# Group statistics from one TensorE product in place of two, in a fused two-block convolution kernel

## What was changed

VectorE spreads each partition's mean over four columns, one for each block (zero in the other three), by a new constant mask, beside its mean and its variance. One product with `average` then gives every partition a quarter of each of its channel's four block means, their mean and the mean of the variances. VectorE forms the four offsets, sums a quarter of their squares with an accumulating operation, and adds the mean variance and epsilon. The second product, its two semaphores and VectorE's `variance` go; one `keep_warm` product between the two in the setup goes as well, and in the setup VectorE waits for the constants before its own statistic.

```diff
-            def column_mean(rhs, dst, after, b, done):
+            def column_mean(i, after, b, done):
                 pe.wait_ge(after, per(b, 1, 1))
-                nc.tensor.matmul(dst, const("average"), rhs, start=True, stop=True).then_inc(done, 1)
+                nc.tensor.matmul(ps_own, const("average"), own[i][:], start=True, stop=True).then_inc(done, 1)
...
                 pe.wait_ge(consts_in, 16)
-                column_mean(own[0][:, 0:1], ps_mean, x_own, 0, x_mean)
-                keep_warm(1)
-                column_mean(spread[0][:], ps_var, x_spread, 0, x_var)
+                column_mean(0, x_own, 0, x_mean)
                 keep_warm(2)
...
                 if ahead:
-                    column_mean(own[0][:, 0:1], ps_mean, x_own, t + 1, x_mean)
+                    column_mean(0, x_own, t + 1, x_mean)
                 fill(1)
...
-                if ahead:
-                    column_mean(spread[0][:], ps_var, x_spread, t + 1, x_var)
                 fill(2)
...
-                    column_mean(own[1][:, 0:1], ps_mean, y_own, t, y_mean)
+                    column_mean(1, y_own, t, y_mean)
                 fill(2)
                 idle(1)
                 if kern:
                     place_kernel(k)
-                if first:
-                    column_mean(spread[1][:], ps_var, y_spread, t, y_var)
                 fill(CHUNKS * K)
...
             def own_stats(i, link, own_done):
-                V.memset(spread[i][:], 0.0)
-                link(V.bn_aggr(own[i][:], bn[i][:]))
-                V.tensor_copy(spread[i][:], own[i][:, 1:2]).then_inc(own_done, 1)
-
-            def mean_offset(i, b, link, mean_done, mean_at, spread_done):
+                link(V.bn_aggr(own[i][:, 4:6], bn[i][:]))
+                V.tensor_scalar(own[i][:, 0:4], const("own_block"), own[i][:, 4:5], None, ALU.mult
+                                ).then_inc(own_done, 1)
+
+            def moments(i, b, link, mean_done, mean_at, vareps_done):
+
                 dve.wait_ge(mean_done, per(b, 1, 1))
-                link(V.tensor_copy(mean_at[:], ps_mean))
-                link(V.tensor_tensor(offs[i][:], own[i][:, 0:1], mean_at[:], ALU.subtract))
-                V.scalar_tensor_tensor(spread[i][:], offs[i][:], offs[i][:], own[i][:, 1:2],
-                                       ALU.mult, ALU.add).then_inc(spread_done, 1)
-
-            def variance(i, b, var_done, vareps_done):
-                dve.wait_ge(var_done, per(b, 1, 1))
-                V.tensor_scalar(vareps[i][:], ps_var, EPS_GN, None, ALU.add).then_inc(vareps_done, 1)
+                V.tensor_copy(mean_at[:], ps_own[:, 4:5])
+                link(V.tensor_scalar(offs[i][:], ps_own[:, 0:4], 4.0, ps_own[:, 4:5], ALU.mult, ALU.subtract))
+                link(V.scalar_tensor_tensor(offs_sq[i][:], offs[i][:], 0.25, offs[i][:], ALU.mult, ALU.mult,
+                                            accum_out=offs_sum[i][:]))
+                V.tensor_scalar(vareps[i][:], ps_own[:, 5:6], EPS_GN, offs_sum[i][:], ALU.add, ALU.add
+                                ).then_inc(vareps_done, 1)
...
+                dve.wait_ge(consts_in, 16)
                 x_link = x_stats_own(0, ins)
-                mean_offset(0, 0, x_link, x_mean, mean_x[0], x_spread)
-                variance(0, 0, x_var, x_vareps)
+                moments(0, 0, x_link, x_mean, mean_x[0], x_vareps)
...
                 if ahead:
-                    mean_offset(0, t + 1, x_link, x_mean, mean_x[1 - slot], x_spread)
+                    moments(0, t + 1, x_link, x_mean, mean_x[1 - slot], x_vareps)
...
-                if ahead:
-                    variance(0, t + 1, x_var, x_vareps)
                 finish(4)
...
-                    mean_offset(1, t, y_link, y_mean, mean[1], y_spread)
+                    moments(1, t, y_link, y_mean, mean[1], y_vareps)
                     finish(5)
                 if kern:
                     spread_kernel(k, 1 - slot)
-                if first:
-                    variance(1, t, y_var, y_vareps)
                 finish(6)
...
+    made["own_block"][:] = p[:, None] // C == np.arange(4)[None]
```

More of the change, by code:

```diff
@@ L64 @@
 RUNS = (((0, QH // 2 + 1, 1), (2, QH // 2, 0)), ((0, QH // 2 + 1, 0), (1, QH // 2, 1)))
-CONSTS = (("left", 2), ("ident", P), ("right", 2), ("blocks", 64), ("average", P), ("ones", P), ("fold", HALVES * C), ("qk_of", 2),
+CONSTS = (("left", 2), ("ident", P), ("right", 2), ("blocks", 64), ("own_block", 4), ("average", P), ("ones", P), ("fold", HALVES * C), ("qk_of", 2),
           ("same_out", K * C),
@@ L128, in build @@
         bn = [sb(f"bn{i}", [P, CHUNKS, 6]) for i in range(2)]
-        own = [sb(f"own{i}", [P, 2]) for i in range(2)]
+        own = [sb(f"own{i}", [P, 6]) for i in range(2)]
         mean = [sb(f"mean{i}", [P, 1]) for i in range(2)]
-        spread = [sb(f"spread{i}", [P, 1]) for i in range(2)]
         vareps = [sb(f"vareps{i}", [P, 1]) for i in range(2)]
         rstd = [sb(f"rstd{i}", [P, 1]) for i in range(2)]
-        offs = [sb(f"offs{i}", [P, 1]) for i in range(2)]
+        offs = [sb(f"offs{i}", [P, 4]) for i in range(2)]
+        offs_sq = [sb(f"offs_sq{i}", [P, 4]) for i in range(2)]
+        offs_sum = [sb(f"offs_sum{i}", [P, 1]) for i in range(2)]
         mean_x = [sb(f"mean_x{s}", [P, 1]) for s in range(2)]
@@ L185, in build @@
         ps_place = mats[:, 0:K * K * C].rearrange("p (k m) -> p k m", k=K)
-        ps_mean, ps_var = cols[:, 0:1], cols[:, 2:3]
+        ps_own = cols[:, 20:26]
         ps_maxT = cols[0:1, 128:256]
@@ L201, in build @@
         x_mean = sem("x_mean")
-        x_spread = sem("x_spread")
-        x_var = sem("x_var")
         x_vareps = sem("x_vareps")
@@ L227, in build @@
         y_mean = sem("y_mean")
-        y_spread = sem("y_spread")
-        y_var = sem("y_var")
         y_vareps = sem("y_vareps")
```

## What the kernel has to compute

```python
def _gn(v, G=32, eps=1e-05):
    B_, C_, H_, W_ = v.shape
    g = v.reshape(B_, G, C_ // G, H_, W_)
    m = jnp.mean(g, axis=(2, 3, 4), keepdims=True)
    s = jnp.var(g, axis=(2, 3, 4), keepdims=True)
    return ((g - m) / jnp.sqrt(s + eps)).reshape(v.shape)

x = x + _L0_conv_ref(_gn(x), L0_conv_w_phi, L0_conv_w_theta, L0_conv_w_g, L0_conv_w_mask)
x = x + _L1_conv_ref(_gn(x), L1_conv_w_qk, L1_conv_weight, L1_conv_temperature)
```

## Where the time went without the edit

| | before |
|---|---|
| median of 3 runs | 494.23 us (493.82 to 495.84) |
| the profiled execution | 493.74 us, span 491.6 us |
| TensorE matmuls (PE) busy | 465.9 us, 95% of the span |
| VectorE (DVE) busy | 257.4 us, 52% |
| ScalarE (ACT) busy | 202.8 us, 41% |
| GpSimd (POOL) busy | 25.1 us, 5% |
| chain that ended last | PE 85%, DVE 6%, ACT 3% |
| mean granted TensorE clock | 0.986 |

### Profiler output for the unedited kernel

How to read it: one execution, slowest core, us unless ns; L and a number is a source line. 1 busy time by engine, 2 the same in 40 slices (tenths; PEclk the granted TensorE clock), 3 DMA queues, 4 the chain that set the end, 5 groups by cost and what they waited for, 6 DMA issues and landing times.

```text
span 491.6 us, 8889 instructions
## 1 busy us (share of the span) xinstructions
PE 465.9 (95%) x3664; PEld 216.2 (44%) x3664; DVE 257.4 (52%) x681; ACT 202.8 (41%) x403; POOL 25.1 (5%) x37
## 2 busy tenths in 40 slices
PE   5998899989999999999999999999999999789995
PEld 2353353534453445433553456344534454235431
DVE  6757551576167627564557536762565045923321
ACT  1043554356334544374436444554246343612100
POOL 1000000100010001000100001000100000000000
PEclk9999799999999999999999999999999999979999
DMA  8901860189039914693449523980329141501144
GB/s 227 211 0 40 174 131 28 50 183 203 28 93 206 231 38 117 146 241 87 113 90 258 131 62 86 250 195 22 101 50 206 47 118 27 136 10 44 45 113 102
DMA packets 51860, 57.02 MB, mean 116 GB/s; under 512 B 5686, under 2 KB 42444, under 8 KB 50892
## 3 DMA queue, kind: packets, MB, share of 16 engines
q1 hardware_dynamic: 51820, 56.45, 49.1%
HBM read 17.95 MB, written 16.78 MB: 71 GB/s over the span
## 4 chain that ended last, share of the span: by engine, by line
PE 85%; DVE 6%; ACT 3%; SPq 2%; DMA 2%; issue 1%; POOL 0%; ACTq 0%; POOLq 0%
PE conv_ps L440 33%; PE wide L518 12%; PE mats L538 6%; PE wide L507 6%; PE wide L573 5%; PE conv_ps L643 4%; PE wide L492 4%; PE mats L556 3%; PE wide L528 2%; ACT raw L1117 2%; PE mats L544 2%; DVE band L897 2%; PE cols L450 2%; DVE bn L932 1%; DMA xin<-x 1%; PE mats L462 1%
## 5 line engine op out<-in xcount | busy, mean ns | idle before, releaser
L440 PE MATMUL conv_ps<-band,conv_w 128*64 128x512 f32 x768 | 181.5, 602 | 1.6 <-DVE x L776 1.4
L440 PEld LDWEIGHTS conv_ps<-band,conv_w 128*64 128x64 f32 x768 | 48.3, 135 | 85.5 <-issue 74.7
L776 DVE SCALAR_TENSOR_TENSOR x<-conv_ps,x 128x512 f32<-128x512 f32 x64 | 43.9, 686 | 57.7 <-PE conv_ps L440 57.1
L1117 ACT ACTIVATE raw<-wide,neg_max 128x512 f32<-128x512 f32 x64 | 43.1, 685 | 58.6 <-PE wide L507 58.6
L1047 ACT ACTIVATE band<-x,neg_mr,rstd 64x4096 f32<-64x4096 f32 x15 | 57.0, 3803 | 21.6 <-PE conv_ps L440 13.0
L1134 ACT ACTIVATE x<-wide,mean_x 128x512 f32<-128x512 f32 x64 | 39.5, 686 | 58.9 <-PE wide L573 58.8
L518 PE MATMUL wide<-band,weight_sb 128*64 128x462 f32 (+1 forms) x192 | 59.2, 773 | 3.8 <-DVE band L897 3.8
L932 DVE BATCH_NORM_STATS2 bn<-x 128x6 f32<-128x512 f32 x64 | 40.1, 682 | 33.8 <-ACT x L1134 33.8
L884 DVE TENSOR_SCALAR_CACHE_REDUCE raw<-wide 128x512 f32<-128x512 f32 x64 | 40.4, 688 | 9.5 <-PE wide L492 9.4
L803 DVE BATCH_NORM_STATS2 bn<-xin 128x6 f32<-128x512 f32 x64 | 38.9, 678 | 2.9 <-DMA xin<-x 2.9
L964 DVE COPY sums<-cols 128x2 f32<-128x2 f32 x8 | 1.3, 159 | 63.9 <-PE cols L687 63.9
(11 more groups left out here) (107 smaller groups left out, 376.6 us busy)
## 6 DMA issues: line engine op xcount, KB each, us to landing
out<-x SPq DMA_DIRECT2D x128, 128.0 KB, 2.4
band<-band SPq DMA_DIRECT2D x29, 503.8 KB, 6.1
xin<-x SPq DMA_DIRECT2D x28, 512.0 KB, 8.5
kT<-kT SPq DMA_DIRECT2D x14, 196.0 KB
kT<-kT_ends SPq DMA_DIRECT2D x14, 196.0 KB
xin<-x SPq DMA_DIRECT2D x8, 192.0 KB, 4.4
weight_sb<-weights SPq DMA_DIRECT2D x1, 816.5 KB, 7.5
xin<-x SPq DMA_DIRECT2D x4, 128.0 KB, 5.4
```

The source lines that it names most:

```text
L440: mm = nc.tensor.matmul(conv_ps[64 * h:64 * h + 64, c % CONV_BANKS, :], conv_w[slot][:, h, kw, :], band[slot][h][:, PPC * c:PPC * (c + 1), ...
L776: V.scalar_tensor_tensor(y, conv_ps[:, c % CONV_BANKS, :].rearrange("p (g w) -> p g w", w=W), 0.0, y, ALU.max, ALU.add).then_inc(y_out, 1)
L1117: A.activation(logits[:, r, i, :, IC * h:IC * (h + 1)], turned_in[:, i], ACT.Exp, bias=neg_max[:, i:i + 1], accum_out=part[:, i, n:n + 1]) ...
```

## Forecast, written ahead of the run

TensorE, busy 95% of the span, was taken as the bound. Input statistic -2.2, given back at transfers +1.1, start -1.3, second norm +1.3 and -0.7 sum to -1.8 us: 494.2 to 492.4 us, range 489.6 to 494.6 us.

## Timing with the edit

The kernel needs nearly the same time, 0.44% less.

The changed kernel takes 491.11 us (median of 12 runs, 490.37 to 492.68) where the kernel before, run beside it, takes 493.24 us (12 runs, 491.99 to 495.84). The ratio is 0.9956, with a 95% interval of 0.9936 to 0.9976: 2.1 us less, 0.44%. The profiled execution took 490.37 us (span 488.2 us), 3.4 us less than the profiled execution of before, so that pair shows more than the medians do.

A forecast was written before the change was run, and what follows sets the result against it.

The forecast's parts named there:

- Within 0.5%: Whole kernel: the measured time stays within 0.5% of the kernel before; chance 0.57.
- these round trips: Setup and first steps, without a convolution: 1.3 us won at the input statistic, 0.7 us at the second norm's.
- the wrong row: First steps and setup: TensorE idle 1.8 us in five waits on the spread, 1.3 us of it counted as won.
- The last convolution chunk: Second norm's statistic, six steps: the chunk waits for a PSUM bank, so about 1.3 us is lost instead of won.
- the longer VectorE chain: Before the last chunk's bank evacuation: four operations instead of three, one with an accumulator, 0.2 to 0.25 us later.
- The transfers that take back half: Correlation: shifted rows' DMA starts no earlier, so 1.1 us, half of the input statistic's 2.2 us, is given back.
- The input statistic: Full steps, between second product and convolution: about 0.31 us of TensorE goes in seven steps, 2.2 us.

## Afterwards

### Why the prediction was right in its total and wrong in a step

**The total.** The prediction gave 492.4 us, 1.8 us less than before, with a range of 489.6 to 494.6 us; measured was 491.11 us, 2.1 us less than the 493.24 us of before in the same runs. "Within 0.5%" was the likeliest case, and it came: the ratio is 0.9956. That the sum came so near is in part luck. It gave back 1.1 us at transfers that took nothing back, and it counted 1.0 us too much at the start (1.9 us for the input statistics of the setup and the first two steps, where 0.9 us were won); the two errors nearly cancel. And it had no term for the clock, which has a share in the measured 2.1 us.

**The main cause.** The gain lies in the setup and in steps 0 and 1, the steps of the first two images, where no convolution covers a statistic and its chain of VectorE, TensorE and VectorE sets the end. With the change made there alone the kernel took 490.78 us; with the change made in all later steps alone it took 493.77 us, as before (ratio 0.9995). The shorter chain wins 0.40 us in the setup (from the first statistic to the first product 4.54 us in place of 4.94 us), 0.49 us in step 0 (the next image's input statistic, from mean to standard deviation 1.42 us in place of 1.91 us) and 0.60 us at the second norm's statistic in step 1, 1.5 us in all. The prediction put 2.0 us on these round trips (1.3 us for the input statistic and 0.7 us for the second one), the right place and a little too much. But the price was read off the wrong row. It took 1.3 us out of 1.8 us for which TensorE stood idle until VectorE had written the second product's operand; 1.6 us of that were weight loads, beside matmuls still running, and the matmuls stood idle for 0.2 us. What was won is not idle time of TensorE but the length of the chain through VectorE and TensorE. In step 0 it is VectorE and not TensorE that passes the gain on: it normalises and takes statistics for 7.8 us without a gap behind that chain.

**The last convolution chunk: right.** The prediction held that dropping the second product of the second norm would win nothing in six steps, since the chunk behind it waits for a PSUM bank, and that the longer VectorE chain would cost 0.2 to 0.25 us. The traces show 0.20 us lost in each of the six steps. Only 0.13 us of it come from that chain; the other 0.07 us are lost earlier, at the statistic's product, behind a new VectorE operation that the prediction did not count (0.23 us in place of a copy of 0.15 us). With the evacuation moved ahead of the statistic the chunk started 0.37 us earlier relative to the kernel's making than in the change, and the time fell to 489.75 us. So the bank was the cause. A spare product put back at that place cost nothing.

**The transfers that take back half: wrong.** The step that failed is the 1.1 us that the prediction gave back at the correlation, whose operands come by DMA: TensorE would come there earlier, the transfers would not, and half of the gain would be waited away. TensorE kept all of the 0.29 us in each of the five steps; the matmuls of the correlation stood idle on those transfers for 0.3 us in all, less than the 0.7 us before. The prediction had read four waits, 3.3 us in all, as time that TensorE lost. Three of them, 2.6 us, were weight loads, which run beside earlier matmuls; in a step where nothing was waited for the load stood idle for 0.84 us as well. Only the fourth, 0.65 us, held the matmuls. A wait of the weight loads is not a wait of the matmuls. The mechanism itself can occur: with five filler products put into the kernel before, TensorE came 1.9 us ahead, and two steps' transfers took that back. Why they did so there and not in the changed kernel is open.

**The input statistic: right in size, counted too often.** The prediction put TensorE's saving from the removed second product at 0.31 us a step and 2.2 us for seven steps. Measured were 0.29 us in five steps, 1.45 us; the other two have no convolution, and what they won is in the chain above. These five and the six lost chunks nearly cancel (-1.45 and +1.20 us), which is why the later steps alone win nothing.

**What the prediction did not see: the clock.** Before, TensorE stands idle for 2.86 us ahead of the first image's second statistic, and then its granted clock is 0.50 from 50.7 to 57.4 us; after the change the gap is 2.42 us and the half speed ends by 54.5 us. In the profiled pair TensorE wins 1.55 us there, at the start of step 1, and with the clock up only 0.04 us. Over many runs it is worth less: with two more filler products, which nobody reads, in the gap, the clock stays at 1.00 there, and the kernel before takes 491.90 us and the changed one 490.05 us. So of the measured 2.1 us some 1.2 (by the ratios) to 1.9 us (by the medians) are the change's own, and the remainder is put down to the clock. Two other readings fall in between: the pieces of the traces that do not need the clock add up to 1.8 us, and at the same mean granted clock of 0.989 six runs of the changed kernel have a median of 491.0 us and seven of the kernel before, run beside the experiments, 492.6 us. The intervals are too wide to divide it closer. The Trainium skill, on the page "TensorE: Matmul & The Clock Gate" (section "HAM oscillation — how this bites in real kernels"), counts the cost of a throttled stretch as its length times the share of the clock that is missing, half here. Where TensorE binds, the traces agree: in the kernel with the change in later steps alone a half-clock stretch of 3.4 us from 85 us put TensorE back by 1.7 us. At 50 us they do not. By that rule before's stretch of 6.8 us would cost an estimated 3.4 us. With the two fillers, and so without the stretch, TensorE came 2.3 us further ahead there in the trace, and the median of the runs fell by 1.55 us. What took up the rest was not tried.

**The longer VectorE chain.** In the trace the sum of squares is two rows: the operation itself, 0.16 us, and a read of its accumulator, 0.08 us. The Trainium skill's page "VectorE: DVE Perf Modes" (section "Two Vector instructions with no wait between them") says that an operation that also writes out an accumulator is two instructions. The trace agrees.

### What to carry to other kernels

Ask of a removed instruction what else must be ready before its successor may start: here the bank behind it was free 0.06 us before it was needed, so a product of 0.3 us bought nothing, and VectorE's longer chain cost 0.2 us. Price a small change first where the pipeline is not yet full: a round trip between engines was worth 0.4 to 0.6 us at three of the five statistics in its setup and first two steps, and the full steps together won next to nothing. Read idle time of the matmuls apart from that of the weight loads: 3.3 us of waits at the correlation held 0.65 us of lost time. And read the granted clock beside each stretch of a pair of profiles before the difference is put down to the work: two filler products in a gap of 2.86 us won 1.55 us, nearly as much as the change.

### What the hardware showed beyond that

- The half-clock stretch is not tied to the gap alone. With the same gap of 2.86 us, the kernel with the change in the later steps alone was granted 0.72 from 51 to 57 us, and half speed once more from 85 us; the kernel with VectorE's evacuation moved ahead of the statistic, whose gap was the changed kernel's 2.42 us, had its first stretch near 83 us. Each of the ten profiles has one more near 430 us, of 3.4 or 6.8 us. What places them was not settled.
- The same small TensorE product (a weight load of 128 x 128 and one column) cost 0.29 us behind another small product and 0.11 us ahead of it.
- How long TensorE waits at the correlation for the shifted rows differs between kernels whose work there is the same: 0.7 us before, 2.5 us before with five fillers, none in that with the change in the first steps alone. What delays those transfers was not tried.
